# One attention mask on TensorE alone, and a fourth gate term on GpSimd

## The chip, the cores and the metric

The program runs on one core of a Trainium2 chip. The metric is the device time of one execution in microseconds, the median over several runs; a lower number is better. The core has five engines, each of which works through its own list of instructions in order and waits on semaphores: PE (TensorE, matrix products into PSUM banks), DVE (VectorE), ACT (ScalarE), POOL (GpSimd) and SP (SyncE, which here only issues DMAs).

## The reference

Four sequences of 512 tokens with 256 features pass through four layers, all in float32: a causal transformer block whose result is mixed with its input by one gate per sequence (layer 0), an adapter with an expert per sequence (layer 1), a feed-forward block with an expert per sequence (layer 2), and a transformer block with an attention bias and a mask (layer 3). Only two places matter here:

```python
# layer 0, g is one number per sequence
x2 = x1 + ff
return x + g * (x2 - x)
# layer 3, 16 heads, bias 4 x 16 x 512 x 512, mask 4 x 1 x 512 x 512
scores = jnp.einsum('bhqd,bhkd->bhqk', q / math.sqrt(HEAD_DIM), k)
scores = scores + attention_bias
scores = jnp.where(src_mask, -jnp.inf, scores.astype(jnp.float32))
probs = jax.nn.softmax(scores, axis=-1).astype(v.dtype)
```

## The kernel before, in words

**Units.** Attention runs eight times: four sequences in layer 0 (causal) and four in layer 3 (biased), in the order of ATTENTIONS. Each attention is cut into 64 units, one for a head and a tile of 128 queries, so there are 512 units, 256 of them biased. The attentions 3, 5, 6 and 7 are the biased ones (units 192 to 255 and 320 to 511).

**What a biased unit does.** PE multiplies queries and keys into one of two score banks (scores, L1643). If the unit's mask is on PE, a second product follows into the same bank: the identity times a 128x512 bf16 table that is -1e30 where a key is masked (L1647). DVE adds the bank and the bias in one instruction that also takes the row's maximum (maxima, L1357), ACT makes the exponentials and their sum (exponentials, L992), PE transposes the result in four pieces (turn, L1664), ACT or DVE copies it back (L1000, L1365), and PE multiplies it with the values (L1678). PE runs at most two units of scores ahead: the score matmul of unit U waits for the maximum of unit U-2.

**Bias and mask.** The bias of two units (a pair) comes with one DMA of 512 KB into a ring of six pairs (load_bias, L636), issued by SP. The mask of a tile of queries is loaded as bytes and turned into the -1e30 table on POOL, two instructions for each tile (mask_term, L944). One table of a sequence serves all heads, so there are four tables to an attention, and the one for a tile is made in POOL's list four ticks ahead of the first unit that uses it. PE's mask product waits for it (mask_neg).

**Who adds the mask.** The function mask_sides decides for each pair, from the planned PE load and the planned DVE load of the eight ticks around it. Where PE has little planned, the mask is a product on PE (ON_PE): 80 of the 128 pairs, 160 units. For the other 48 pairs, 96 units, POOL adds the table to the bias in place, in four pieces of 128x256 to a pair (mask_pair, L955); DVE's maxima then waits for POOL's four pieces (masked) in place of the DMA (bias_in). Nearly all of these 96 units lie beside feed-forward blocks.

**The order of the work.** A list EVENTS, written out by hand, says at which tick (one unit each) an engine does which step of the dense work: norms, projections, feed-forward (hidden L1551 and ff_out L1564 on PE, gelu L1045 on ACT, ff_add L1320 to L1326 on DVE) and so on. All engines walk the same ticks, each in its own list. POOL's list holds the reciprocal roots of the norms (inverse_root, L922 to L926), the mask steps above, and sums that prepare a residual (res_out, res_l0, res_l2, res_l3).

**The gate.** For the sequences in GATE_ON_POOL (0, 1, 2), res_l0 on POOL makes four passes over the four tiles of x1 (L882, L885, L890, L893), 16 instructions, after which ff_add on DVE is one instruction for each half (L1322). For sequence 3 POOL does the first two passes alone (res_l0_short), and ff_add is two instructions for each half (L1325, then L1326, with a wait between).

The lines that decide it:

```python
            sides.append(sum(load.get(t, 0) for t in range(U - 3, U + 5)) < 8 * PE_MASK_UNDER)
                    elif j % 2 == 0:
                        v.wait_ge(masked, PIECES * POOL_PAIRS[p])
                on_pe = l == 1 and ON_PE[bias_pair(U)]
                if on_pe:
                    pe.wait_ge(mask_neg, 2 * (NT * ATTENTIONS[a][0] + t + 1))
```

Of the kernel before, what the change touches and what calls it, by code (L numbers as in the profile page):

```python
# [37 lines left out]
UNITS = H * NT  # L38
# [5 lines left out]
BIAS_RING = 6  # L44
# [8 lines left out]
ALU = mybir.AluOpType  # L53
# [24 lines left out]
BIASED = {a: n for n, a in enumerate(a for a, (_, l) in enumerate(ATTENTIONS) if l == 1)}  # L78
# [12 lines left out]
EVENTS = []  # L91
SLOTS = 4
RSQRT_STEPS = 4 + 3 * 3
ROOT_ON_DVE = [(0, 0), (1, 0)]
GATE_ON_POOL = (0, 1, 2)


def at(tick, engine, step, *args):
# [3 lines left out]
def plan_norm(t, s, k):  # L102
# [16 lines left out]
    if k == 1:  # L119
        at(t + 6, "p", "res_l0" if s in GATE_ON_POOL else "res_l0_short", s)  # L120
    if k == 6:
# [208 lines left out]
def order(engine, step, key):  # L330
# [4 lines left out]
    for _, _, k in found:  # L335
# [21 lines left out]
V_LOAD = {"stats": 8, "rsqrt": 2, "apply": 9, "apply_late": 9, "feature_half": 7, "feature_cols": 4, "rest": 8, "lo": 8, "v": 8, "residual": 7,  # L357
          "ff_add": 8, "expert": 3, "up_add": 7}
# [9 lines left out]
def copy_sides():  # L368
# [7 lines left out]
    for U in range(ALL_UNITS):  # L376
# [8 lines left out]
        else:  # L385
# [7 lines left out]

PE_LOAD = {"turn_tokens": 9, "qk": 17, "v": 17, "project": 17, "hidden": 17, "ff_out": 34, "turn_expert": 2, "down": 9, "expert": 5,
           "up": 9}
PE_MASK_UNDER = 5


def mask_sides():

    load = {}
    for t, e, step, _ in EVENTS:
        if e == "pe":
            load[t] = load.get(t, 0) + PE_LOAD.get(step, 0)
        elif e[0] == "v":
            load[t] = load.get(t, 0) - V_LOAD.get(step, 0)
    sides = []
    for a in BIASED:
        for U in range(UNITS * a, UNITS * (a + 1), 2):
            sides.append(sum(load.get(t, 0) for t in range(U - 3, U + 5)) < 8 * PE_MASK_UNDER)  # L410
    return sides


ON_PE = mask_sides()
POOL_PAIRS = [n + 1 - sum(ON_PE[:n + 1]) for n in range(len(ON_PE))]

LOADS_A = 8
LOADS_V = 2
# [6 lines left out]
def build(nc, T, out):  # L425
    with ExitStack() as ctx:
# [3 lines left out]
        def sem(name):  # L430
            return ctx.enter_context(nc.semaphore(name))
# [41 lines left out]
        bias = sb("bias", [P, BIAS_RING, 2, S])  # L473
# [5 lines left out]
        negmask = sb("negmask", [P, NT, S], BF16)  # L479
# [59 lines left out]
        w1_in = sem("w1_in")  # L539
        w2_in = sem("w2_in")  # L540
        bias_in = [sem(f"bias_in{i}") for i in range(BIAS_RING)]
        masked = sem("masked")
        tok = [sem(f"tok{k}") for k in range(6)]
        t_psum = sem("t_psum")
        hT_a = sem("hT_a")
# [50 lines left out]
        def bias_pair(U):  # L596

            return (BIASED[U // UNITS] * UNITS + U % UNITS) // 2
# [151 lines left out]
        def _(pool):  # L750
# [127 lines left out]
            def res_l0(s):  # L878
# [7 lines left out]
                res_landed()  # L886
                if s not in GATE_ON_POOL:
                    return
# [57 lines left out]
                if m + 2 < NT * B:  # L946
                    mask_load(m + 2)

            def mask_pair(n, t):

                pool.wait_ge(bias_in[n % BIAS_RING], 16 * (n // BIAS_RING + 1))
                for i in range(PIECES):
                    keys = slice(i % 2 * PIECE, (i % 2 + 1) * PIECE)
                    b_n = bias[:, n % BIAS_RING, i // 2, keys]
                    pool.tensor_tensor(b_n, b_n, negmask[:, t, keys], ALU.add).then_inc(masked, 1)  # L955
                pool.wait_ge(masked, PIECES * POOL_PAIRS[n])

            for m in range(2):
                mask_load(m)
            steps, do = dense_steps("p"), {"res_l0": res_l0, "res_l0_short": res_l0, "res_out": res_out, "res_l2": res_l2, "ada_rows": ada_rows, "res_l3": res_l3, "res_l3_half": res_l3_half}  # L960
            for U in range(FIRST, LAST + 1):

                for step, args in steps.get(U, []):
                    if step == "inverse_root":
                        inverse_root(*args)
                V = U + MASK_AHEAD
                if 0 <= V < ALL_UNITS and V // UNITS in BIASED and V % 2 == 0:
                    a, _, c, t, e, j, _, _ = unit(V)
                    if e == 0 and j == 0 and (c, t) in ([(0, 0), (0, 1), (1, 2), (1, 3)] if a == LAST_ATT else [(0, x) for x in range(NT)]):
                        if BIASED[V // UNITS]:  # L970
                            before = max(x for x in BIASED if x < V // UNITS)
                            pool.wait_ge(s_psum, UNITS * before + UNITS // 2 + 2 * GH * (t + 1))
                        mask_term(NT * ATTENTIONS[V // UNITS][0] + t)
                    if not ON_PE[bias_pair(V)]:
                        mask_pair(bias_pair(V), t)
                for step, args in steps.get(U, []):
                    if step != "inverse_root":
                        do[step](*args)
# [131 lines left out]
        def _(v):  # L1110
# [232 lines left out]
            def maxima(U):  # L1343
                a, l, c, t, e, j, hd, n = unit(U)
                m = mrow[:, U % ROW_RING:U % ROW_RING + 1]
                if l == 0:
                    v.wait_ge(s_psum, U + 1)
                    v.tensor_reduce(m, score_bank[U % 2][:, 0:n], AX_X, ALU.max, negate=True).then_inc(max_done, 1)  # L1348
                else:
                    p = bias_pair(U)  # L1350
                    if j % 2 == 0 and ON_PE[p]:
                        v.wait_ge(bias_in[p % BIAS_RING], 16 * (p // BIAS_RING + 1))
                    elif j % 2 == 0:
                        v.wait_ge(masked, PIECES * POOL_PAIRS[p])
                    v.wait_ge(s_psum, U + 1)

                    v.tensor_tensor_reduce(out=prob_of(U), in0=score_bank[U % 2][:], in1=prob_of(U), scale=-1.0,  # L1357
                                           scalar=3e38, op0=ALU.add, op1=ALU.min, accum_out=m).then_inc(max_done, 1)
# [38 lines left out]
            for U in range(FIRST, max(LAST + 1, ALL_UNITS + NORM_AT + 1)):  # L1397
# [8 lines left out]
                V = U - SUM_AT  # L1406
                if 0 <= V < ALL_UNITS and V % BATCH == 0:
                    invert(V // BATCH)
                V = U - NORM_AT
# [10 lines left out]
        def _(pe):  # L1420
# [212 lines left out]
            def scores(U):  # L1633
                a, l, c, t, e, j, hd, n = unit(U)
                if U == 0:
                    pe.wait_ge(early_q_done, 4)
                    pe.wait_ge(early_k_done, 4)
                if U == 2 * HH or U % UNITS in ((0, BATCH) if a == LAST_ATT else (0, UNITS // 2)) and U:
                    pe.wait_ge(stack_in[hd // HH], 96 * (a + 1))
                if U >= 2:  # L1640
                    pe.wait_ge(p_done if unit(U - 2)[1] == 0 else max_done, U - 1)
                on_pe = l == 1 and ON_PE[bias_pair(U)]
                mm = pe.matmul(score_bank[U % 2][:, 0:n], qs[:, hd, t * P:(t + 1) * P], ks[:, hd, 0:n],  # L1643
                               start=True, stop=l == 1 and not on_pe)
                if on_pe:
                    pe.wait_ge(mask_neg, 2 * (NT * ATTENTIONS[a][0] + t + 1))
                    mm = pe.matmul(score_bank[U % 2][:], identb[:], negmask[:, t, :], start=False, stop=True)  # L1647
                if l == 0:
                    mm = pe.matmul(score_bank[U % 2][:, n - P:n], identb[:], causal[:], start=False, stop=True)  # L1649
                mm.then_inc(s_psum, 1)  # L1650
# [45 lines left out]
            for U in range(FIRST, max(LAST + 1, ALL_UNITS + NORM_AT + 1)):  # L1696
# [6 lines left out]
                V = U - VALUES_AT  # L1703
                if 0 <= V < ALL_UNITS and V % GH == 0:
                    values(V // GH)
                V = U - SPREAD_AT
# [13 lines left out]
UP_BANK = (2, 0)  # L1720
MASK_AHEAD = 4
RES_STEPS = {"res_l0": 4 * NT, "res_l0_short": 2 * NT, "res_l3_half": NT // 2}
PIECES = 4
PIECE = S // 2
CONST_IDENT = 2
CONSTS = CONST_IDENT + 8
# [32 lines left out]
```

## Time and profile before

| | |
|---|---|
| runs | 1099.62, 1099.99 and 1102.78 us, median 1099.99 us |
| profiled execution | 1096.47 us, span of its instructions 1094.7 us |
| granted TensorE clock, mean | 0.994 |
| PE busy | 990.5 us, 90% |
| DVE, ACT, POOL busy | 678.3 us (62%), 682.4 us (62%), 334.1 us (31%) |
| chain that ended last | PE 62%, DVE 14%, issue 10%, ACT 10%, DMA 2%, POOL 1% |

The profiled execution is one run, 3.5 us under the median of the others. "Busy" is the time in which an engine had at least one instruction running. Matmuls overlap: the next starts before the last one's end, so the time that a matmul costs PE is read from one start to the next, not from its duration. The chain is followed back from the last instruction, at each step to what released it; its shares tell which engine's work set the end. Where a row tells of idle time, the arrow names what ended it; "remote" stands where the trace has no instruction for the event.

### The profile page before, as it was taken

The page shows a single profiled execution, that of the slowest core. Times are in us where ns is not written, and L with a number is a line of the kernel's source. Part 1 is how long each engine was busy: PE and PEld are TensorE (multiplying, and loading weights), DVE is VectorE, ACT ScalarE, POOL GpSimd, SP SyncE. Part 2 cuts the span into 40 slices and gives each one's busy share as a digit, 9 for nine tenths or more (in the row PEclk, how much of TensorE's full clock was granted, in tenths as well). Part 3 has the DMA queues.
Part 4 walks back from the last instruction along what each step waited for, and adds up shares of the span by engine and source line. Part 5 has one row for each costly group of instructions (what it writes and reads, how often), then busy time and mean ns, then how long its engine had stood idle before and what let it go on. Part 6 is the DMA issues. An engine that isn't in the chain of part 4 may idle for free.

```text
span 1094.7 us, 22343 instructions
## 1 busy us (share of the span) xinstructions
PE 990.5 (90%) x7849; PEld 674.9 (62%) x7936; DVE 678.3 (62%) x1731; ACT 682.4 (62%) x1581; POOL 334.1 (31%) x546
## 2 busy tenths in 40 slices
PE   8878889898899999988889898899898999899898
PEld 6545557566556577566556476566576657657677
DVE  6778662737744747835773666755747764664761
ACT  4657564764675766765665656675666775665761
POOL 7410140201510751750220130550652353074101
PEclk9999999999999999999999999999999999999999
DMA  6898326024261644854734137568477477953610
GB/s 185 178 200 245 60 77 133 23 71 85 64 140 57 138 130 146 195 194 152 146 92 106 49 104 176 169 195 202 138 174 215 138 217 200 237 189 127 229 61 20
DMA packets 118385, 154.80 MB, mean 141 GB/s; under 512 B 12988, under 2 KB 80956, under 8 KB 118276
## 3 DMA queue, kind: packets, MB, share of 16 engines
q1 hardware_dynamic: 114196, 147.57, 50.5%
q0 software_dynamic: 1936, 3.97, 1.6%
q10 hardware_dynamic: 2144, 1.84, 0.5%
q8 instruction: 65, 1.06, 0.4%
q14 instruction: 44, 0.36, 0.1%
HBM read 134.47 MB, written 18.88 MB: 140 GB/s over the span
## 4 chain that ended last, share of the span: by engine, by line
PE 62%; DVE 14%; issue 10%; ACT 10%; DMA 2%; POOL 1%; SPq 0%; another core or an unknown queue 0%; DVEq 0%; ACTq 0%; POOLq 0%
PE bank L1564 14%; PE bank L1551 11%; PE bank L1664 10%; PE bank L1678 6%; PE bank L1509 5%; PE bank L1643 4%; DVE mrow L1348 3%; DVE bias L1357 3%; DMA bias<-in_fside_Bx16xSxS 2%; PE bank L1537 2%; PE bank L1522 2%; PE bank L1647 2%; ACT prob L989 2%; DVE pT L1365 2%; ACT pT L1000 2%
## 5 line engine op out<-in xcount | busy, mean ns | idle before, releaser
L992 ACT ACTIVATE bias<-bias,mrow 128x512 f32<-128x512 f32 x256 | 184.0, 719 | 186.5 <-DVE mrow L1357 184.9
L1357 DVE CUSTOM_DVE_ANT_0 bias<-bank,bias 128x512 f32<-128x512 f32 x256 | 175.4, 688 | 201.0 <-PE bank L1643 79.2
L989 ACT ACTIVATE prob<-bank,mrow 128x128 f32<-128x128 f32 (+3 forms) x256 | 134.8, 527 | 181.6 <-DVE mrow L1348 179.6
L1348 DVE TENSOR_REDUCE mrow<-bank 128x1 f32<-128x128 f32 (+3 forms) x256 | 124.2, 487 | 168.0 <-PE bank L1649 166.9
L922 POOL TENSOR_TENSOR norm_rows_t<-norm_rows_t,minus_half 128x4 f32<-128x4 f32 x23 | 23.8, 1033 | 595.2 <-DVE norm_rows_t L1219 595.1
L1664 PEld LDWEIGHTS bank<-ident,bias 128*128 128x128 f32 x1024 | 123.4, 141 | 92.5 <-ACT bias L992 33.6
L1664 PE MATMUL bank<-ident,bias 128*128 128x128 f32 x1024 | 154.8, 274 | 26.8 <-ACT pT L1000 23.0
L1643 PE MATMUL bank<-ks,qs 128*128 128x512 bf16 (+3 forms) x425 | 143.4, 338 | 30.7 <-ACT prob L989 27.6
L1551 PE MATMUL bank<-hT,w 128*128 128x512 f32 x352 | 165.1, 596 | 2.4 <-ACT gT L1045 1.6
L1564 PE MATMUL bank<-w,gT 128*128 128x256 f32 x704 | 160.4, 381 | 0.0
L1365 DVE COPY pT<-bank 128x512 f32<-128x512 f32 (+3 forms) x273 | 156.1, 572 | 2.6 <-PE bank L1664 1.6
L955 POOL TENSOR_TENSOR bias<-bias,negmask 128x256 f32<-128x256 f32 x192 | 126.8, 693 | 51.0 <-DMA bias<-in_fside_Bx16xSxS 48.8
L1564 PEld LDWEIGHTS bank<-w,gT 128*128 128x128 f32 x704 | 130.3, 190 | 18.1 <-issue 2.2
L1664 PE MATMUL bank<-ident,prob 128*128 128x128 f32 x640 | 116.5, 281 | 14.0 <-ACT pT L1000 9.1
L1000 ACT ACTIVATE pT<-bank 128x512 f32<-128x512 f32 (+3 forms) x239 | 122.8, 514 | 0.0
L1678 PE MATMUL bank<-pT,va 128*32 128x128 f32 x3328 | 118.6, 278 | 3.4 <-DVE ctxn L1384 2.0
L1643 PEld LDWEIGHTS bank<-ks,qs 128*128 128x128 bf16 x512 | 50.1, 98 | 105.1 <-ACT prob L989 56.9
L1678 PEld LDWEIGHTS bank<-pT,va 128*32 128x32 f32 x3328 | 83.8, 110 | 24.9 <-issue 21.5
L1664 PEld LDWEIGHTS bank<-ident,prob 128*128 128x128 f32 x640 | 70.5, 144 | 37.0 <-issue 24.2
L1551 PEld LDWEIGHTS bank<-hT,w 128*128 128x128 f32 x352 | 60.8, 190 | 52.3 <-issue 50.0
L1647 PE MATMUL bank<-negmask,identb 128*128 128x512 bf16 x160 | 60.6, 379 | 5.6 <-issue 2.4
L1649 PE MATMUL bank<-causal,identb 128*128 128x128 bf16 x256 | 57.0, 223 | 2.1 <-ACT prob L989 0.9
(181 smaller groups left out, 1233.3 us busy)
## 6 DMA issues: line engine op xcount, KB each, us to landing
bias<-in_fside_Bx16xSxS SPq DMA_DIRECT2D x128, 512.0 KB, 4.1
w<-in_L_cond_W SPq DMA_DIRECT2D x16, 1024.0 KB, 5.6
qs<-q_parts SPq DMA_DIRECT2D x30, 384.0 KB, 9.4
ks<-k_parts SPq DMA_DIRECT2D x30, 384.0 KB, 11.2
q_parts<-parts SPq DMA_DIRECT2D x80, 128.0 KB
k_parts<-parts SPq DMA_DIRECT2D x48, 128.0 KB
w<-in_L_cond_Wi SPq DMA_DIRECT2D x4, 1024.0 KB, 5.1
w<-in_L_cond_Wo SPq DMA_DIRECT2D x4, 1024.0 KB, 5.4
```

Of the source, the lines that this page charges most:

```text
L955: pool.tensor_tensor(b_n, b_n, negmask[:, t, keys], ALU.add).then_inc(masked, 1)
L989: act.activation(prob_of(U), score_bank[U % 2][:, 0:n], ACT.Exp, bias=mrow[:, U % ROW_RING:U % ROW_RING + 1], accum_out=rsum[:, U % ROW_RI ...
L992: act.activation(prob_of(U), prob_of(U), ACT.Exp, scale=-1.0, bias=mrow[:, U % ROW_RING:U % ROW_RING + 1], accum_out=rsum[:, U % ROW_RING: ...
L1000: act.activation(pT[:, U % PT_RING, 0:n // P, :], turn_bank[U % 2][:, 0:n].rearrange("p (k q) -> p k q", q=P), ACT.Identity).then_inc(pt_a, 1)
L1348: v.tensor_reduce(m, score_bank[U % 2][:, 0:n], AX_X, ALU.max, negate=True).then_inc(max_done, 1)
L1357: v.tensor_tensor_reduce(out=prob_of(U), in0=score_bank[U % 2][:], in1=prob_of(U), scale=-1.0, scalar=3e38, op0=ALU.add, op1=ALU.min, accu ...
L1365: v.tensor_copy(pT[:, U % PT_RING, 0:n // P, :], turn_bank[U % 2][:, 0:n].rearrange("p (k q) -> p k q", q=P)).then_inc(pt_v, 1)
L1551: mm = pe.matmul(dense_bank[FF_BANK[j]][:], w1[:, c, j * P:(j + 1) * P], hT[:, c, :], start=c == 0, stop=c == ND - 1)
L1564: mm = pe.matmul(dense_bank[FF_OUT_BANK[t // 2]][:, (t % 2) * D:(t % 2 + 1) * D], gT[:, j, t * P:(t + 1) * P], w2[:, j, :], start=j == 0, ...
L1643: mm = pe.matmul(score_bank[U % 2][:, 0:n], qs[:, hd, t * P:(t + 1) * P], ks[:, hd, 0:n], start=True, stop=l == 1 and not on_pe)
L1664: mm = pe.transpose(turn_bank[U % 2][:, k * P:(k + 1) * P], prob_of(U)[:, k * P:(k + 1) * P], ident[:])
L1678: mm = pe.matmul(ctx_bank[32 * j:32 * (j + 1), t % 2 * P:(t % 2 + 1) * P], v_h, pT[:, (GH * w + j) % PT_RING, k, :], start=e == 0 and k == ...
```

## The change

All 256 biased units now add the mask by a product on PE. The planner mask_sides, the lists ON_PE and POOL_PAIRS, the function mask_pair, its semaphore and its place in POOL's loop go; maxima on DVE waits for the bias's DMA for every pair. Sequence 3 joins GATE_ON_POOL, so that its res_l0 has 16 POOL instructions in place of 8 and its ff_add two DVE instructions in place of four.

```diff
-GATE_ON_POOL = (0, 1, 2)
+GATE_ON_POOL = (0, 1, 2, 3)
...
-ON_PE = mask_sides()
-POOL_PAIRS = [n + 1 - sum(ON_PE[:n + 1]) for n in range(len(ON_PE))]
...
-            def mask_pair(n, t):
-
-                pool.wait_ge(bias_in[n % BIAS_RING], 16 * (n // BIAS_RING + 1))
-                for i in range(PIECES):
-                    keys = slice(i % 2 * PIECE, (i % 2 + 1) * PIECE)
-                    b_n = bias[:, n % BIAS_RING, i // 2, keys]
-                    pool.tensor_tensor(b_n, b_n, negmask[:, t, keys], ALU.add).then_inc(masked, 1)
-                pool.wait_ge(masked, PIECES * POOL_PAIRS[n])
-
...
-                    if not ON_PE[bias_pair(V)]:
-                        mask_pair(bias_pair(V), t)
...
-                    if j % 2 == 0 and ON_PE[p]:
+                    if j % 2 == 0:
                         v.wait_ge(bias_in[p % BIAS_RING], 16 * (p // BIAS_RING + 1))
-                    elif j % 2 == 0:
-                        v.wait_ge(masked, PIECES * POOL_PAIRS[p])
                     v.wait_ge(s_psum, U + 1)
...
-                on_pe = l == 1 and ON_PE[bias_pair(U)]
+                on_pe = l == 1
```

## Rows read from the trace of the kernel before

**Rows 1.** The page's first section: each engine's busy time, share, instructions.
```profile
PE 990.5 (90%) x7849; PEld 674.9 (62%) x7936; DVE 678.3 (62%) x1731; ACT 682.4 (62%) x1581; POOL 334.1 (31%) x546
```

**Rows 2.** Busy time in the seven stretches where POOL adds the mask.
```profile
core 0: us, PE busy (x) PEld busy (x) DVE busy (x) ACT busy (x) POOL busy (x), PEclk, DMA share, GB/s
371.98:418.21 46.23, 45.86 (x320) 32.75 (x324) 22.15 (x55) 29.08 (x55) 25.11 (x38) 1.00 0.49 153
458.95:503.40 44.45, 41.49 (x304) 29.46 (x308) 20.66 (x49) 25.58 (x47) 19.52 (x30) 1.00 0.55 173
...
sum 268.83, PE 261.36 PEld 185.83 DVE 130.25 ACT 166.50 POOL 131.01; mean PE 37.34 PEld 26.55 DVE 18.61 ACT 23.79 POOL 18.72
```

**Rows 3.** The chain that ended last, 888 to 910 us, shares by line.
```profile
by line: PE bank L1551 54.5%; PE bank L1664 19.4%; PE bank L1678 13.8%; PE bank L1643 6.9%; PE bank L1564 5.8%; issue 0.5%
```

**Rows 4.** Groups: busy us, mean ns | idle us; then DVE's waits (us, times) before L1357.
```profile
L955 POOL TENSOR_TENSOR bias<-bias,negmask 128x256 f32<-128x256 f32 x192 | 126.8, 693 | 51.0 <-DMA bias<-in_fside_Bx16xSxS 48.8
L1647 PE MATMUL bank<-negmask,identb 128*128 128x512 bf16 x160 | 60.6, 379 | 5.6 <-issue 2.4 <-ACT prob L989 1.0 <-DVE pT L1365 0.6
...
  PE bank L1643: 79.2, 50
...
  remote: 49.5, 25
  POOL bias L955: 9.5, 5
```

**Rows 5.** Timeline of PE: start, duration, instruction, where a mask product stands.
```profile
755.21 0.38 PE L1643 MATMUL bank<-ks,qs 128*128 128x512 bf16 x1
755.43 0.38 PE L1647 MATMUL bank<-negmask,identb 128*128 128x512 bf16 x1
755.64 0.60 PE L1664 MATMUL bank<-ident,bias 128*128 128x128 f32 x4
```

**Rows 6.** Timelines of POOL and DVE around 470 us (in brackets idle before).
```profile
470.27 1.92 POOL L955 TENSOR_TENSOR bias<-bias,negmask 128x256 f32<-128x256 f32 x3 [7.06 <-DMA bias<-in_fside_Bx16xSxS]
...
472.85 0.69 DVE L1357 CUSTOM_DVE_ANT_0 bias<-bank,bias 128x512 f32<-128x512 f32 x1 [5.16 <-POOL bias L955]
```

**Rows 7.** Timeline of POOL: the gate passes of sequence 2; then sequence 3.
```profile
447.05 3.64 POOL L890 TENSOR_SCALAR x<-x,gate 128x256 f32<-128x256 f32 x4
450.78 3.98 POOL L893 TENSOR_TENSOR x<-x,xy 128x256 f32<-128x256 f32 x4
...
694.08 3.69 POOL L882 TENSOR_TENSOR x<-x,xy 128x256 f32<-128x256 f32 x4 [8.98 <-DVE h L1232]
697.84 2.78 POOL L885 TENSOR_TENSOR x<-x,b 128x256 f32<-128x256 f32 x4
700.71 1.78 POOL L944 TENSOR_SCALAR negmask<-maskraw 128x256 bf16<-128x256 uint8 x2
```

**Rows 8.** Timelines of PE, DVE and ACT at unit 344.
```profile
706.26 0.38 PE L1647 MATMUL bank<-negmask,identb 128*128 128x512 bf16 x1
...
706.78 0.69 DVE L1357 CUSTOM_DVE_ANT_0 bias<-bank,bias 128x512 f32<-128x512 f32 x1 [0.20 <-PE bank L1647]
...
708.52 0.71 ACT L992 ACTIVATE bias<-bias,mrow 128x512 f32<-128x512 f32 x1
```

**Rows 9.** Groups of the gate on DVE; timelines of DVE and, behind it, PE.
```profile
L1326 DVE SCALAR_TENSOR_TENSOR xy<-x,gate,xy 128x512 f32<-128x512 f32 x2 | 1.5, 751 | 0.1
L1325 DVE TENSOR_TENSOR x<-bank,x 128x512 f32<-128x512 f32 x2 | 1.4, 683 | 0.0
...
743.46 0.75 DVE L1326 SCALAR_TENSOR_TENSOR xy<-x,gate,xy 128x512 f32<-128x512 f32 x1
...
753.12 0.21 PE L1574 MATMUL bank<-ident,exp_w 64*64 64x64 f32 x1 [0.30 <-DVE xy L1326]
```

**Rows 10.** Two lines of DVE with two SBUF inputs: duration ns min/median/max.
```profile
L1248 DVE SCALAR_TENSOR_TENSOR xy<-xy,norm_rows_t,ln x16: 471/474/998, 210.0 to 780.3; 128x256 f32<-128x256 f32 x16
...
L1282 DVE TENSOR_TENSOR parts<-gT,parts x32: 681/693/1220, 16.8 to 883.5; 128x512 bf16<-128x512 f32 x32
```

More of the change, by code:

```diff
@@ L395 @@
            "up": 9}
[L396 to L411, printed above, removed]
-ON_PE = mask_sides()
-POOL_PAIRS = [n + 1 - sum(ON_PE[:n + 1]) for n in range(len(ON_PE))]
 LOADS_A = 8
@@ L541, in build @@
         bias_in = [sem(f"bias_in{i}") for i in range(BIAS_RING)]
-        masked = sem("masked")
         tok = [sem(f"tok{k}") for k in range(6)]
@@ L1722 @@
 RES_STEPS = {"res_l0": 4 * NT, "res_l0_short": 2 * NT, "res_l3_half": NT // 2}
-PIECES = 4
 PIECE = S // 2
```

## The prediction

> **What bounds the kernel now.** I read the page's engine shares first: PE is busy 90% of the span, DVE and ACT 62%, POOL 31% [rows 1]. An average says little, and the change touches only the 96 biased units whose mask is added on POOL, so the next view is the busy time in the stretches that hold them, seven windows of 268.83 us together, from the first score matmul of such a run of units to the first behind it [rows 2]. There PE is busy 261.36 us, 97%, which leaves 7.5 us of idle time; DVE is busy 130 us and ACT 166 us. Busy is not the same as full for PE, because matmuls overlap, so I looked at the chain of waits in one of these stretches: from 888 to 910 us it is PE's own work except for 0.5%, with the two lines of the feed-forward products, the transposes, the values and the score matmuls [rows 3]. There the time is the sum of what PE's instructions take from start to start. Outside the seven stretches the change adds nothing to PE, since those units have their mask there already.
>
> Then the question is whether POOL's masks hold anybody up now. POOL spends 126.8 us on 192 pieces, four to a pair, so 48 pairs or 96 units [rows 4]. The view of what DVE waits for before its maximum shows POOL five times, 9.5 us in all [rows 4]. "Remote", 25 times and 49.5 us, could be mistaken for POOL; but all 25 lie at units whose score matmul has no record in the trace (some matmul records are missing), and the score matmul is then what ended the wait, as in the 50 waits of 79.2 us that are named [rows 4]. So DVE waits for PE in these stretches, and hardly ever for the mask.
>
> **The change part by part.**
>
> *1. 96 more products on PE.* The price of one is read between starts, not from its 379 ns: a score matmul at 755.21, its mask product at 755.43, the transposes at 755.64, so the mask product pushes the transposes by 0.21 us; I use 0.216 us, which is what 512 columns take in such dense rows [rows 5]. Loading the identity hides behind the matmul ahead of it, as it does there. 96 x 0.216 = 20.7 us. Idle time of PE could take some of it: 7.5 us in all, of which 2.96 us lie in the one stretch from 458.95 on [rows 2]; that part is point 2. Of the other 4.5 us most are short waits for a copy behind DVE's maximum. The new product stands ahead of that maximum, so these waits move along with it and don't absorb it. I take 1.5 us as hidden, a third; the bounds are 0 and 4.5 us. So +19.2 us.
>
> *2. POOL's pieces go, and with them DVE's wait.* The one place where it is on the path is at 470 us: the bias lands, POOL starts at 470.27, and DVE's maximum starts at 472.85 after an idle time of 5.16 us [rows 6]. Without POOL DVE starts where POOL does, 2.6 us sooner. What is late next is PE, which had dense work beside most of DVE's wait: in the whole stretch it is idle 2.96 us [rows 2]. I count 2.0 us, two thirds of that, between 0 and 2.6. -2.0 us. The other waits for POOL are shorter, and PE is behind them.
>
> *3. Gate of sequence 3.* On DVE two adds of 0.683 us go, each with a semaphore's round trip, and the other two instructions stay at about 0.75 us [rows 9]. The first half is covered by ff_out on PE. Behind the second PE stands idle 0.30 us for DVE [rows 9], then goes on with transposes that need the same result. I count -0.5 us, between 0 and -1.4 us (both adds).
>
> *4. The same step on POOL's queue.* Eight instructions are added to sequence 3's res_l0. The same passes for sequence 2 took from 447.05 to 454.76, which with one gap ahead makes 7.8 us [rows 7]. What is queued behind them on POOL is the mask table of the last tile of queries in that attention: made from 700.71 to 702.49 now [rows 7], used by PE at 706.26, at unit 344 [rows 8]. With 7.8 us more it is ready at 710.3, and PE, in order, waits with the score bank half done: 4.0 us. How much of that is lost? Before, unit 344's maximum started at 706.78 and its exponentials at 708.52, because ACT was still busy with other steps [rows 8]. After: product at 710.3, maximum at 710.8, exponentials at 711.5, so 3.0 us later than 708.52, and the copies that PE needs next stand behind them on ACT. I take +2.9 us, between 0 (all of it swallowed by what follows) and 4.0. The gate's result itself is needed by the first half of ff_add, whose last instruction starts at 743.46 [rows 9], some 35 us later: no cost. No root of a norm stands behind it in that part of POOL's list. For the other tables the margin is unchanged.
>
> *5. The shared port.* DVE instructions that read two SBUF tensors take 471 to 480 ns or 681 to 693 ns at most places, but up to 998 and 1220 ns at others [rows 10], and the long ones all lie beside POOL's work. Counted in the timelines, 18 long ones lie beside L955 pieces. L1357, which reads one input from PSUM, doesn't change. Nearly all lie where PE is the bound, so I count -0.8 us; the bounds are 0 and 18 times the 0.52 us between 474 and 998, 9.4 us. The Trainium skill has this as a rule (SBUF — State Buffer, section "SBUF: two separate sides"): a DVE instruction with two SBUF inputs and a GpSimd instruction exclude each other for a whole instruction. The trace agrees in kind; by that rule alone DVE would get back all of the 9.4 us, and the sum would be 8.6 us lower than I make it. It speaks for the change, and stands in the rival of no change below.
>
> *6. Costed at nothing.* Semaphore waits that go from POOL and DVE: those waits were behind PE. Bias DMAs: same count, same issue points, and no mask piece is left to delay a use. POOL's freed 126.8 us: nobody waits for them.
>
> **The sum**: 19.2 - 2.0 - 0.5 + 2.9 - 0.8 = +18.8 us. Against the profiled execution's 1096.5 us that is 1115.3 us. The median of the runs is 3.5 us above it, at 1100.0; to that I add the same, 1118.8, and give 1118.
>
> **The rivals.**
>
> *Forecast, 0.91*: PE pays, 1107 to 1125.
>
> *No change, 0.05*: PE's idle time and the port give it back. All 7.5 us of idle time are used, DVE's 9.4 us are on the path, the gate saves 1.4 us and the late table costs nothing: 20.7 - 7.5 - 9.4 - 1.4 = +2.4, 1102.4 us. That is within 0.3% (3.3 us), about what a measurement of this kernel can tell from no change. For it speaks that the long instructions are real [rows 10]; against it, that DVE is busy less than half of these stretches [rows 2], so a shorter DVE instruction there mostly lengthens its wait for PE.
>
> *Faster, 0.04*: DVE's waits for POOL set the pace, not PE, and PE's 97% is drain time of overlapping matmuls with room for the products. Then the 9.5 us of waits for POOL and the 1.4 us of the gate come off: 1100.0 - 10.9 = 1089 us. It decides only if the true room on PE is over 20.7 us in these stretches, eight in a hundred, and the chain at 888 us, with next to no wait, leaves none.
>
> *The late table does more harm within the forecast*: it costs all 4.0 us, and nothing else is hidden: 20.7 + 4.0 = 24.7, 1124.7 us. It is the upper end of the range.
>
> That the change doesn't do what it says I can't see: no condition is left on the product.
>
> **How the numbers follow.** The predicted time is that of the forecast. The range goes from 1107, where all 7.5 us of idle time, half of the port's 9.4 us and the gate's 1.4 us are given back and the table's wait is hidden (20.7 - 7.5 - 4.7 - 1.4 = 7.1), to 1125, the upper bound; with the two other cases and a tail of the forecast about 0.17 lies outside. Slower by over 0.3%: 0.91, the forecast; within 0.3%: 0.05; faster: 0.04.
>
> **What would show it.** In the changed kernel's profile L1647 should have 256 products and PE some 20 us more of starts; the stretches beside the feed-forward blocks, matched by units, should each be longer by 0.2 us a unit, about 3.4 us for 16 units, but the one with the late bias by less, 1 to 2 us. PE should show one wait of 3 to 4 us for POOL's table at unit 344. DVE's wait for POOL before L1357 should be gone, and L1282 and L1248 be long only beside residual sums. Wrong would be: stretches of the same length with more products in them (room on PE), no wait at unit 344 (POOL faster or PE later than I take it), or a mask product that costs PE more than 0.22 us between starts.

## The result, and the profile after

The changed kernel takes 1114.78 us (median of 7 runs, 1111.12 to 1116.94), the kernel before 1099.99 us (7 runs, 1097.6 to 1108.48). The ratio is 1.0128 with a 95% interval of 1.0104 to 1.0152: 14.1 us slower, between 11.4 and 16.7. The prediction was 1118, 18 us slower.

The page's first section after, to set beside [rows 1]:

```profile
PE 1021.7 (92%) x8032; PEld 686.1 (62%) x8032; DVE 671.1 (60%) x1729; ACT 683.0 (61%) x1581; POOL 213.0 (19%) x362
```

POOL has lost 121 us and PE has gained 31 us. PE's figure is not like for like: the kernel before has records of 7849 matmuls for 7936 weight loads, so 87 matmuls are missing from its trace, and the changed kernel has all 8032. To see where the time came from I cut both traces at the same units: the start of the weight load for a unit's score matmul is the cut, and a stretch is named by its units. The seven stretches where POOL had added the mask, after (columns as in [rows 2]):

```profile
core 0: us, PE busy (x) PEld busy (x) DVE busy (x) ACT busy (x) POOL busy (x), PEclk, DMA share, GB/s
374.93:424.61 49.68, 49.68 (x340) 34.32 (x339) 22.15 (x55) 29.28 (x55) 7.48 (x11) 1.00 0.48 145
465.79:510.37 44.58, 44.58 (x325) 31.05 (x324) 19.37 (x48) 25.70 (x47) 0.00 (x0) 1.00 0.56 177
...
sum 283.31, PE 283.27 PEld 195.28 DVE 125.73 ACT 166.67 POOL 24.79; mean PE 40.47 PEld 27.90 DVE 17.96 ACT 23.81 POOL 3.54
```

Together they take 283.31 us against 268.83 [rows 2], +14.5 us. The first is 3.45 us longer for its 16 units, 0.216 us a unit and so exactly the price of the product; PE's idle time in it is zero now. The second, the one with the late bias, has grown by 0.1 us only. DVE's waits before its maximum, by what ended them (us, times), answer to [rows 4]:

```profile
  PE bank L1613: 222.1, 148
  DMA bias<-in_fside_Bx16xSxS: 2.6, 1
```

No wait for POOL is left; one wait of 2.6 us for the bias itself stands in place of 5.16 us at 470 us [rows 6]. At unit 344 the forecast wait is there (timeline of PE, answering to [rows 8]; start, duration, engine and line):

```profile
713.41 0.38 PE L1609 MATMUL bank<-ks,qs 128*128 128x512 bf16 x1
716.51 0.61 PE L1613 MATMUL bank<-negmask,identb 128*128 128x512 bf16 x1 [2.73 <-POOL negmask L923]
716.91 1.06 PE L1630 MATMUL bank<-ident,bias 128*128 128x128 f32 x4
```

What POOL did ahead of it (its timeline, answering to [rows 7]):

```profile
711.80 2.78 POOL L872 TENSOR_TENSOR x<-x,xy 128x256 f32<-128x256 f32 x4
714.68 1.78 POOL L923 TENSOR_SCALAR negmask<-maskraw 128x256 bf16<-128x256 uint8 x2
```

The wait is 2.73 us, not 4.0, since the last gate pass took 2.78 us here and not the 3.98 of sequence 2. But the product after it took 0.61 us in place of 0.38, and four transposes 1.06 in place of 0.60. The busy view of that moment says why, in its PEclk column: the clock was granted at half, 1.2 GHz.

```profile
715.90:719.30 3.40, 2.79 (x33) 2.21 (x37) 2.03 (x5) 1.37 (x4) 1.19 (x2) 0.50 0.07 22
```

So the stretch of units 320 to 346 takes 55.49 us, and before 51.64: 3.8 us. The profiled execution's span is 1115.2 us, 20.5 us over the kernel before, more than the runs say. Of that, 3.0 us arise in the first 192 units, which the change does not touch: two stretches there show mean clocks of 0.97, where the kernel before has 1.00 and 0.99. I put the 3.0 us down to that.

```profile
60.00:110.00 50.00, 40.67 (x441) 24.70 (x443) 40.69 (x102) 32.69 (x101) 5.24 (x10) 0.97 0.91 222
110.00:235.00 125.00, 112.02 (x818) 71.07 (x811) 72.63 (x173) 74.33 (x187) 23.35 (x34) 0.97 0.30 66
```

What is left, 17.4 us, I count as the change: 14.5 us in the seven stretches, 3.8 at units 320 to 346, -1.0 at units 362 to 378, and under 0.6 us in any other place.

### The profile page after: what moved, and what is told of

It reads as the page before. It is cut to its first block, busy times and chain, and to the rows that moved or that the text cites. A ratio compares the mean times of both kernels' runs of the same rounds, so it can differ in the third digit from the quotient of the medians.

```text
span 1115.2 us, 22390 instructions
## 1 busy us (share of the span) xinstructions
PE 1021.7 (92%) x8032; PEld 686.1 (62%) x8032; DVE 671.1 (60%) x1729; ACT 683.0 (61%) x1581; POOL 213.0 (19%) x362
## 4 chain that ended last, share of the span: by engine, by line
PE 70%; DVE 11%; ACT 9%; issue 8%; POOL 2%; DVEq 0%; ACTq 0%; POOLq 0%
PE bank L1530 14%; PE bank L1517 11%; PE bank L1630 11%; PE bank L1644 8%; PE bank L1609 6%; PE bank L1475 5%; PE bank L1613 4%; DVE mrow L1316 3%; PE bank L1503 2%; PE bank L1488 2%; DVE bias L1323 2%; ACT prob L957 2%; PE bank L1414 1%; ACT L957 1%; ACT pT L968 1%
## 5 line engine op out<-in xcount | busy, mean ns | idle before, releaser
L1609 PE MATMUL bank<-ks,qs 128*128 128x512 bf16 (+3 forms) x512 | 176.7, 345 | 33.2 <-ACT prob L957 30.1
L1613 PE MATMUL bank<-negmask,identb 128*128 128x512 bf16 x256 | 97.3, 380 | 2.7 <-POOL negmask L923 2.7
L1013 ACT ACTIVATE gT<-bank,b 128x512 f32<-128x512 f32 x88 | 54.4, 685 | 0.4
```

## The experiments

Twelve kernels were run, each beside runs of the kernel before on the same chip. Single runs of one kernel lie up to 15 us apart (the kernel before, beside e5 to e9: 1095.8 to 1110.77 us), and the medians of two kernels that differ by 2 us can't be told from each other. Stretches cut at the same units can: most that a variant doesn't touch repeat to 0.1 us, apart from places where the granted clock or a DMA differs. Medians of two variants can come from different chips; then the ratios are compared. The table has the runs, the seven stretches together, and three single stretches (us, from the profiled executions).

| kernel | median of runs | ratio to before (95%) | seven stretches | units 320-346 | 346-362 | 362-378 |
|---|---|---|---|---|---|---|
| before | 1099.99 | | 268.8 | 51.64 | 45.99 | 29.16 |
| changed | 1114.78 | 1.0128 (1.0104 to 1.0152) | 283.3 | 55.49 | 47.33 | 28.15 |
| e1 masks alone | 1114.87 | 1.0152 (1.0116 to 1.0188) | 285.2 | 51.64 | 48.92 | 28.16 |
| e2 gate alone | 1102.40 | 1.0023 (0.9997 to 1.0049) | 269.4 | 55.43 | 44.57 | 29.20 |
| e3 table first | 1116.97 | 1.0160 (1.0119 to 1.0201) | 284.2 | 51.63 | 48.32 | 28.16 |
| e4 no mask in the 96 | 1093.94 | 0.9951 (0.9932 to 0.9969) | 265.2 | 51.62 | 45.98 | 28.16 |
| e5 twice in the 96 | 1138.08 | 1.0359 (1.0341 to 1.0378) | 303.7 | 55.78 | 50.79 | 28.16 |
| e6 twice in the 160 | 1131.20 | 1.0313 (1.0291 to 1.0336) | 283.2 | 59.83 | 47.57 | 30.04 |
| e8 all on POOL | 1109.46 | 1.0095 (1.0066 to 1.0125) | 269.0 | 51.51 | 45.90 | 28.38 |
| e9 fewer on PE | 1101.17 | 1.0020 (1.0001 to 1.0039) | 267.3 | 50.76 | 45.90 | 29.12 |
| e10 patched | 1100.49 | 1.0005 (0.9979 to 1.0030) | 266.3 | 51.63 | 45.28 | 28.73 |
| e11 sorted anew | 1097.69 | 0.9983 (0.9963 to 1.0003) | 267.2 | 50.63 | 45.50 | 29.23 |
| e12 one ahead | 1092.19 | 0.9929 (0.9906 to 0.9952) | 267.2 | 49.69 | 45.50 | 29.22 |
| e13 busy wait | 1117.23 | 1.0152 (1.0123 to 1.0181) | 283.6 | 54.25 | 47.69 | 28.19 |

### The two halves of the change: e1 and e2

e1 is the changed kernel without the gate, e2 the kernel before with the gate alone.

```diff
# e1, against the changed kernel
-GATE_ON_POOL = (0, 1, 2, 3)
+GATE_ON_POOL = (0, 1, 2)
# e2, against the kernel before
-GATE_ON_POOL = (0, 1, 2)
+GATE_ON_POOL = (0, 1, 2, 3)
```

> All 256 biased units have their mask as a product on PE, but sequence 3 keeps its short gate step on POOL. Theory (the products cost PE 0.216 us each where PE is the bound, and the longer gate step makes one mask table late): the wait of PE for the table at unit 344 is gone, the stretch of units 320 to 346 takes 51.6 us as in the kernel before (55.5 in the changed one), the seven stretches beside the feed-forward blocks are together 14 to 17 us longer than before, and the whole is 15 to 17 us over the kernel before, within 2 us of the changed kernel, since the gate's gain on VectorE goes with its harm. Rival (the late table is most of the loss): over 5 us under the changed kernel. Rival (the wait at unit 344 has another cause than the gate): that stretch stays at 55 us.

> The kernel before with only the gate moved: sequence 3 has 16 instructions on POOL, the masks stay where they were. Theory: the table is ready some 7 us later, PE waits about 3 us at unit 344, of which 1 us is recovered right behind, and VectorE's shorter step gives 1 to 2 us back at the end of that feed-forward block: 0 to +2 us over the kernel before, with the stretch of units 320 to 346 at 54 to 56 us in place of 51.6. Rival (the table has room): that stretch stays at 51.6 us and the whole is 1 to 2 us faster.

In the stretches both came out as the theory has it. Without the gate on POOL the wait at unit 344 is gone (e1's timeline of PE: the mask product follows the score 0.22 us behind it):

```profile
710.53 0.38 PE L1609 MATMUL bank<-ks,qs 128*128 128x512 bf16 x1
710.75 0.38 PE L1613 MATMUL bank<-negmask,identb 128*128 128x512 bf16 x1
```

With the gate alone the wait is there to the hundredth (e2's timeline of PE):

```profile
713.71 0.39 PE L1647 MATMUL bank<-negmask,identb 128*128 128x512 bf16 x1 [2.73 <-POOL negmask L944]
```

and behind it the clock is at half (e2's busy view, PEclk 0.50):

```profile
715.00:718.40 3.40, 3.07 (x29) 2.29 (x22) 3.40 (x6) 2.00 (x5) 3.32 (x5) 0.50 0.24 72
```

So the wait comes from the gate's eight further instructions on POOL and from nothing else, and the products cost the same with or without it: the four stretches of the seven from unit 378 on take the same in e1 and in the changed kernel to 0.01 us. e1's runs are not below the changed kernel's; by the stretches it should be 1.5 to 2.5 us under it, which these runs can't show. e2's seven stretches hold 1.9 us at units 232 to 248 that I can only put down to a clock at half at 479 us in that execution. The two stretches from 320 to 362 together are 100.0 us in e2 and 97.6 in the kernel before: the late table less the gate's gain is 2.4 us there.

### The table moved in front of the gate: e3

```diff
-MASK_AHEAD = 4
+MASK_AHEAD = 8
```

> The changed kernel with the mask tables made eight ticks ahead in POOL's list in place of four, so that the one of unit 344 stands in front of the gate step. Theory: PE's wait at unit 344 goes, the stretch of units 320 to 346 is back at 51.6 us, the gate's gain stays: 2.5 to 3.5 us under the changed kernel, 13 to 15 us over the kernel before. Rival (the wait is hidden by what follows): no change against the changed kernel.

The stretch of units 320 to 346 is back at 51.63 us. The two stretches from 320 to 362 together take 99.95 us, against 102.82 in the changed kernel: the late table costs 2.9 us net, as the stretch behind it recovers 1.0 of the 3.8. Against e1, which has no late table either, the stretch of units 346 to 362 is 0.60 us shorter: that is the gate's gain. The whole was not faster in the runs (1116.97 us), so that half of the expectation is not shown; the profiled execution has 2.1 us more than the kernel before at units 214 to 232, where its clock was at half at 462 us, and 1.8 more at 438 to 466, where it was at half at 978 us.

### What POOL's masks cost: e4

In the 96 units neither POOL nor PE adds the mask; this part of the computation is left out.

```diff
-                    if not ON_PE[bias_pair(V)]:
-                        mask_pair(bias_pair(V), t)
...
-                    if j % 2 == 0 and ON_PE[p]:
+                    if j % 2 == 0:
                         v.wait_ge(bias_in[p % BIAS_RING], 16 * (p // BIAS_RING + 1))
-                    elif j % 2 == 0:
-                        v.wait_ge(masked, PIECES * POOL_PAIRS[p])
```

> The kernel before with the mask left out in the 96 units where POOL added it: neither POOL nor PE adds it there. Theory (POOL's masks cost the kernel before next to nothing but the one late bias at 470 us): 2 to 4 us under the kernel before, of which 2 to 3 us in the stretch of units 232 to 248, the six others each within 0.5 us. Rival (POOL's pieces hold VectorE up through the port that both share): every one of the seven stretches 0.5 to 2 us shorter, together 9 to 12 us.

The seven stretches, with the second (the late bias) and the sum:

```profile
461.75:502.88 41.13, 40.87 (x304) 29.49 (x308) 19.05 (x47) 25.57 (x47) 0.00 (x0) 1.00 0.52 178
...
sum 265.18, PE 260.72 PEld 185.87 DVE 127.14 ACT 166.07 POOL 24.57; mean PE 37.25 PEld 26.55 DVE 18.16 ACT 23.72 POOL 3.51
```

268.83 - 265.18 = 3.65 us, of which 3.3 at the late bias (44.45 to 41.13), 0.3 at units 378 to 384 and nothing in the rest: the theory, with the late bias a little dearer than expected. What that one wait of DVE cost is seen in the kernel before. ACT's exponentials start late behind the maximum, and behind them in its list stand a table load of 1.28 us and the gelu. PE waits for the maximum and then for that gelu, 2.70 us in all between 472.7 and 476.5 us with a short gap between; e4 has no such wait there (ACT's timeline, then PE's):

```profile
473.59 0.72 ACT L992 ACTIVATE bias<-bias,mrow 128x512 f32<-128x512 f32 x1 [4.72 <-DVE mrow L1357]
474.42 1.28 ACT L1045 ACT_TABLE_LOAD   x1
...
473.61 0.39 PE L1643 MATMUL bank<-ks,qs 128*128 128x512 bf16 x1 [0.87 <-DVE mrow L1357]
...
476.45 1.98 PE L1551 MATMUL bank<-hT,w 128*128 128x512 f32 x4 [1.57 <-ACT gT L1045]
```

But 1.0 us more went at units 362 to 378, outside the seven stretches, where no mask was changed. There DVE has a norm to apply. Before, two pairs of its instructions took 1.39 and 1.65 us with POOL's pieces for the coming units beside them, and PE waited for what they write (the kernel before's timelines of DVE, POOL and PE):

```profile
777.61 1.39 DVE L1248 SCALAR_TENSOR_TENSOR xy<-xy,norm_rows_t,ln 128x256 f32<-128x256 f32 x2
779.54 1.65 DVE L1248 SCALAR_TENSOR_TENSOR xy<-xy,norm_rows_t,ln 128x256 f32<-128x256 f32 x2
...
779.42 2.93 POOL L955 TENSOR_TENSOR bias<-bias,negmask 128x256 f32<-128x256 f32 x4 [1.10 <-DMA bias<-in_fside_Bx16xSxS]
...
781.25 0.44 PE L1448 MATMUL bank<-ident,xy 128*128 128x128 f32 x2 [0.38 <-DVE xy L1248]
```

In e4, and in the changed kernel too, each pair takes 0.88 (e4's timeline of DVE):

```profile
776.37 0.88 DVE L1246 SCALAR_TENSOR_TENSOR xy<-xy,norm_rows_t,ln 128x256 f32<-128x256 f32 x2
...
777.77 0.87 DVE L1246 SCALAR_TENSOR_TENSOR xy<-xy,norm_rows_t,ln 128x256 f32<-128x256 f32 x2
```

So the port is on the path in one place, worth 1.0 to 1.3 us; the rival's 9 to 12 us are ruled out. The runs are 4.9 per mille faster (5.4 us), between 3.4 and 7.5, a little more than the 3.7 us between the two profiled spans.

e1 and e4 differ, but for a wait, by the 96 products alone. e1's sum is

```profile
sum 285.21, PE 281.55 PEld 195.20 DVE 128.05 ACT 167.96 POOL 24.88; mean PE 40.22 PEld 27.89 DVE 18.29 ACT 23.99 POOL 3.55
```

so the products cost 285.21 - 265.18 = 20.0 us of the 20.7 they take on PE.

### A second product: e5 and e6

The changed kernel makes the product twice, in e5 in the 96 units, in e6 in the other 160.

```diff
-                    mm = pe.matmul(score_bank[U % 2][:], identb[:], negmask[:, t, :], start=False, stop=True)
+                    for last in (False, True) if not ON_PE[bias_pair(U)] else (True,):
+                        mm = pe.matmul(score_bank[U % 2][:], identb[:], negmask[:, t, :], start=False, stop=last)
```

(e6 has the condition the other way round; in both, mask_sides and ON_PE are put back to tell the units apart.)

> The changed kernel with the mask product made twice in the 96 units that POOL served before (the masked scores are then twice as low, which changes nothing in the result). Theory (PE is full beside the feed-forward blocks): each further product costs 0.216 us, 19 to 21 us over the changed kernel, the seven stretches 3.4 us longer for 16 units. Rival (PE's idle time took part of the first product and takes part of the second): under 15 us.

> The changed kernel with the mask product made twice in the other 160 units, those that had their mask on PE in the kernel before. There PE has idle time, 31 us in these 286 us. Theory (the product stands ahead of VectorE's maximum on the way of each unit, so idle time of PE doesn't hide it): more than half of 160 x 0.216 = 34.6 us, 17 to 34 us over the changed kernel. Rival (PE's idle time hides it, which is the reason for the mask's place there): under 10 us.

e5, the seven stretches:

```profile
sum 303.72, PE 301.34 PEld 204.63 DVE 125.66 ACT 167.47 POOL 24.97; mean PE 43.05 PEld 29.23 DVE 17.95 ACT 23.92 POOL 3.57
```

303.72 - 283.31 = 20.4 us, 0.213 us a product: PE is full there. The runs say more than the 19 to 21 us expected: the median lies 23.3 us over the changed kernel's, and by the two ratios to the kernel before it is 25. Why is open. In the other 160 units the picture is between theory and rival. The nine stretches that hold them take 345.69 us in e6 and 328.66 in the changed kernel (the last one cut at the end of the program):

```profile
sum 345.69, PE 321.57 PEld 218.72 DVE 230.06 ACT 218.58 POOL 74.79; mean PE 35.73 PEld 24.30 DVE 25.56 ACT 24.29 POOL 8.31
```

17.0 us, 0.11 us a product, half of its price. The runs say 16.4 us by the medians and 20 by the two ratios, so they don't fix it better. Part of the 17.0, up to 2 us, is a clock at half for 6.8 us behind the late table in e6. So PE's idle time hides about half there, though the product stands ahead of the maximum there too. If so, the kernel before might gain from a better place for the mask.

### More pairs on POOL: e8 and e9

```diff
# e8
-ON_PE = mask_sides()
+ON_PE = [False for _ in mask_sides()]
# e9
-PE_MASK_UNDER = 5
+PE_MASK_UNDER = 0
```

> The kernel before with no mask product on PE: POOL adds the mask of all 128 pairs, 512 pieces of about 0.67 us, 340 us of POOL beside its other work. Theory: in the stretches of short units POOL is late (2.7 us of pieces for a pair, against 2 x 1.3 to 1.8 us a pair takes there) and VectorE waits for it: the stretches of units 438 to 466 and 482 to 512 longer by 5 us or more each, the whole 0 to 30 us over the kernel before. Rival (the product is on the way of a unit and POOL's pieces are not): up to 25 us faster.

> The kernel before with the planner's threshold at 0 in place of 5: 38 pairs have the mask on PE in place of 80, POOL adds it for 90. Theory (a product costs 0.1 to 0.2 us also where PE has idle time, and POOL has time for most of these pairs): 2 to 15 us faster than the kernel before, lost again wherever POOL is late. Rival (the products are hidden there): no change, or slower by POOL's lateness and the port.

e8 is 9.5 per mille slower than the kernel before. DVE now waits 15 times and 28.1 us for POOL, and POOL is busy 34.40 of 36.04 us at units 448 to 466, 95%, where the stretch grew by 5.2 us. First e8's waits of DVE (us, times, longest):

```profile
DVE bias L1357 <- POOL bias L955: 28.1, 15, 5.9
```

Then its busy view of units 448 to 466, in which POOL stands fifth:

```profile
949.92:985.96 36.04, 26.80 (x271) 19.28 (x277) 23.64 (x63) 21.68 (x52) 34.40 (x55) 0.91 0.77 198
```

The clock is at 0.91 in that stretch, so part of the 5.2 us is the clock. At units 482 to 512 I had expected a loss of 5 us; it was 1.5. Another 3.5 us were lost at units 192 to 198 and 3.8 at 394 to 420. e9, with 90 pairs on POOL, is at 1.0020, and the expected gain did not come: 0.9 us at units 320 to 346, 2.0 at 232 to 248 and 1.8 from 482 on were gained, and 2.3 at 192 to 198, 2.1 at 214 to 232, 1.0 at 256 to 320 and 2.8 at 448 to 466 lost. At 192 to 198 and 214 to 232 its clock was at half (at 369.5 and 458.3 us).

### Repairs to the kernel before: e10, e11, e12

e10 takes the kernel before and adds the gate on POOL, the tables eight ticks ahead, and PE for the four late pairs; e11 also has the threshold at 0 and more pairs kept on PE. e12 is e11 with the tables ahead only in the second biased attention. In all three POOL's mask pieces stay four ticks ahead.

```diff
# e10, against the kernel before
+GATE_ON_POOL = (0, 1, 2, 3)
+LATE_PAIRS = (20, 21, 22, 23)
+TABLE_AHEAD = 8
+ON_PE = [side or n in LATE_PAIRS for n, side in enumerate(mask_sides())]
...
-                V = U + MASK_AHEAD
+                V = U + TABLE_AHEAD
# e11, against e10
+PE_MASK_UNDER = 0
+LATE_PAIRS = (0, 1, 2, 19, 20, 21, 22, 23, 44, 45, 94, 96, 97, 98, 99, 100, 101, 102, 103, 104)
# e12, against e11
+                V = U + (TABLE_AHEAD if (U + TABLE_AHEAD) // UNITS == 5 else MASK_AHEAD)
```

> The kernel before with three repairs that the earlier runs point to: the gate of sequence 3 on POOL, the mask tables made eight ticks ahead (so that none is late behind the gate), and the mask of pairs 20 to 23, where POOL was late behind the bias, as a product on PE. Theory: the gate saves 0.6 us, the stretch of units 232 to 248 loses 3.3 us of waits for 1.7 us of products, and PE has no wait at unit 344: 1.5 to 3 us under the kernel before, which the runs can hardly tell from no change but the stretches can. Rival (the late bias sets that stretch, not POOL): no gain in the stretch of units 232 to 248.

> The same three repairs, and the planner's threshold at 0 as in the run with 38 pairs on PE, but with the pairs where POOL was late or short of time there kept on PE (pairs 0 to 2, 19 to 23, 44, 45, 94 and 96 to 104). Theory: the gains of that run in the stretches of units 320 to 346, 394 to 420, 438 to 448 and 482 to 512 add up without its losses at 192 to 198 and 448 to 466: 4 to 7 us under the kernel before. Rival (POOL's further pieces cost elsewhere what they save): within 2 us of the run with the three repairs alone.

> The kernel with the pairs sorted anew, but only the mask tables of the second biased attention (units 320 to 383) are made eight ticks ahead; the others are made four ticks ahead as in the kernel before. Theory (with all tables ahead, POOL's pieces at 366 us fell on VectorE's norm, PE waited for it, and its clock fell to half): the stretch of units 192 to 198 is back at 9.5 us, and the whole is 4 to 6 us under the kernel before. Rival (that stretch is longer for another reason, the gate or the order of pairs): it stays at 12 us or more, and the whole within 3 us of the kernel before.

e10's repairs did what they should: 1.6 us less at units 232 to 248, 0.7 at 346 to 362, no wait at unit 344. But the runs show no gain (1.0005): units 192 to 198 took 12.50 us in place of 9.52, and 2.0 us more went at 214 to 232, behind a half clock at 459 us, and 1.6 at 438 to 466. With the table made earlier, POOL's next pieces start at 366.02 and fall on the second half of a norm on DVE; two pairs of instructions take 1.69 and 1.29 us in place of 0.87, PE waits for each of their tiles, and then its clock is at half. The pieces (e10's timeline of POOL):

```profile
366.02 6.13 POOL L956 TENSOR_TENSOR bias<-bias,negmask 128x256 f32<-128x256 f32 x8
```

The norm beside them (its timeline of DVE):

```profile
366.86 1.69 DVE L1250 SCALAR_TENSOR_TENSOR xy<-xy,norm_rows_t,ln 128x256 f32<-128x256 f32 x2
...
369.08 1.29 DVE L1250 SCALAR_TENSOR_TENSOR xy<-xy,norm_rows_t,ln 128x256 f32<-128x256 f32 x2
```

PE behind it (its timeline of PE), of several waits the longest one shown:

```profile
367.89 0.41 PE L1450 MATMUL bank<-ident,xy 128*128 128x128 f32 x2 [0.86 <-DVE xy L1250]
```

And the clock after that (its busy view):

```profile
369.90:373.30 3.40, 3.06 (x22) 1.98 (x24) 2.27 (x6) 1.86 (x6) 3.32 (x6) 0.50 1.05 130
```

By an estimate, the half clock alone is worth some 1.6 of these 3.0 us: e13 has one at 364 us without POOL's pieces beside it, and takes 10.98 us for these units, the changed kernel 9.41.

e11 has the same loss (12.76 us there) and came out 0.17% under the kernel before, within its interval of no change. e12 puts that table back to its old place: the stretch is 9.52 us again, 1.6 us are gained at units 232 to 248, 1.9 at 320 to 346 and 1.8 from 482 on, and the runs are at 0.9929 (0.9906 to 0.9952), 5 to 10 us faster than the kernel before, at or above the 4 to 6 expected. Between the profiled spans it is 5.9 us, with a mean clock of 0.997 in that execution against 0.994. This version is faster than both kernels:

```profile
span 1088.7 us, 22460 instructions
```

### The wait made busy: e13

```diff
-                mm = pe.matmul(score_bank[U % 2][:, 0:n], qs[:, hd, t * P:(t + 1) * P], ks[:, hd, 0:n],
-                               start=True, stop=l == 1 and not on_pe)
+                for again in range(12 if U == 344 else 0, -1, -1):
+                    mm = pe.matmul(score_bank[U % 2][:, 0:n], qs[:, hd, t * P:(t + 1) * P], ks[:, hd, 0:n],
+                                   start=True, stop=again > 0 or l == 1 and not on_pe)
```

> The changed kernel, but PE repeats the score matmul of unit 344 twelve times more (the last one counts), 2.6 us of work in place of most of its wait for the late mask table. The table is as late as in the changed kernel. Theory (the clock fell to half at 716 us because PE had stood idle for 2.7 us): no stretch at half clock there, the stretch of units 320 to 346 1 to 2 us shorter than the 55.5 us of the changed kernel. Rival (the clock falls there by chance, or for another reason): half clock from about 716 us on as in the changed kernel, the stretch at 55 us.

PE now repeats the score matmul 12 times in place of waiting, and waits 0.17 us for the same late table (e13's timeline of PE):

```profile
711.88 2.97 PE L1610 MATMUL bank<-ks,qs 128*128 128x512 bf16 x13
715.02 0.39 PE L1614 MATMUL bank<-negmask,identb 128*128 128x512 bf16 x1 [0.17 <-POOL negmask L923]
```

Its busy view of the 3.4 us behind that:

```profile
715.00:718.40 3.40, 3.24 (x45) 2.19 (x46) 2.84 (x6) 1.97 (x4) 0.63 (x1) 1.00 0.11 28
```

The clock stays whole, and units 320 to 346 take 54.25 us, 1.2 less than the changed kernel's 55.49, with the table just as late. So about 2.6 of the 3.8 us are the wait and 1.2 the clock, which fell where PE stood idle and not where it was kept busy. The runs don't show so small a gain.

## Why the prediction was right, point by point

The forecast was that PE pays, that nothing hides it, and that the gate makes a table late. The terms, predicted and measured:

| point | predicted | measured | from |
|---|---|---|---|
| 1, 96 products | +19.2 | +20.0 | e1 less e4 |
| 2, DVE's wait for POOL | -2.0 | -3.3 | e4, units 232 to 248 |
| 3, gate on DVE | -0.5 | -0.6 | e3 less e1, units 346 to 362 |
| 4, late table | +2.9 | +2.9 | changed less e3, units 320 to 362 |
| 5, port | -0.8 | -1.3 | e4, units 362 to 384 |
| sum | +18.8 | +17.7 | |

The sum of the measured terms, 17.7 us, is close to what the profile shows after its 3.0 us of clock are taken off, 17.4. The runs say 14.1, with the upper end of the interval at 16.7; I can't close the 1 us between. The prediction carried over the 3.5 us by which the kernel before's profiled execution lies under its median; the changed kernel's lies 2.2 us over its median. That offset belonged to the execution that was profiled, not to the kernel.

*Point 1* held: the product's price between starts is its price in a full stretch. Of the 1.5 us that I counted as hidden, 0.7 were. The idle time was smaller than I read it: about 1.9 of the 7.5 us lie at units whose score matmul has no record in that trace. I argued that the product, ahead of the maximum, moves PE's small waits along; no run shows that by itself, and e6 speaks against it as a rule. In the other 160 units, with idle time on PE, e6 shows half a price: what a product costs is read from its stretch.

*Point 2* was too small, and its bound of 2.6 us too. I bounded it by how much sooner DVE could start, and took two thirds of PE's idle time. In e4 nearly all of that idle time goes (PE's 2.95 us in the stretch become 0.25), since PE's second wait, 1.57 us for ACT's gelu, stood behind the same late maximum, and I had no term for ACT; where the rest of the 3.3 us comes from isn't shown. The stretch with the late bias, forecast to grow by 1 to 2 us, grew by 0.1.

*Point 4* is the right number from other parts. I had a wait of 4.0 us of which 2.9 are lost. It was a wait of 2.7 and a half clock behind it, 3.8 together, of which 1.0 is recovered. I had no term for the clock, so that the numbers agree is luck.

*Point 5* had the size nearly right and the reason wrong. I wrote that nearly all long instructions lie where PE is the bound. The ones that counted lie mostly at a norm outside the seven stretches, where PE waits for DVE, and e10 lost 3.0 us at another norm by the same collision and the half clock behind it. The Trainium skill's rule (SBUF — State Buffer, section "SBUF: two separate sides"), that a GpSimd instruction that reads SBUF and a DVE instruction with two SBUF inputs shut each other out for a whole instruction, agrees with 0.88 against 1.65 us for a pair. It does not fit every GpSimd instruction here: beside POOL's mask table (L944, from 365.95 us on in the kernel before) a norm's pair, started at 366.41 us, kept its 0.87 us. Its full price, 9.4 us by my bound, is not what it cost; e4 puts it at 1.3 us.

The rivals: PE has no room (e5), so the faster case was out; the port gave back 1.3 of 9.4 us, so the case of no change was out too.

## What to carry to other kernels

Where one engine is full from start to start, work moved onto it costs its whole price, and where it has gaps it can still cost half of it, as here: look at the stretches, not at the engine's share of the span. When a step grows on a side engine, look for what is queued behind it, and at what time that is used: eight more instructions on GpSimd made TensorE wait 2.7 us for one table. Before moving GpSimd's work in time, look at where VectorE has instructions with two SBUF inputs that somebody waits for.

## What the runs showed of the hardware that I had not expected

PE's granted clock fell to half, 1.2 GHz, at unit 344 in all four runs in which PE stood idle there for the late table: for 3.4 us from 715.9 us on in the changed kernel, from 715.0 in e2 and from 723.3 in e5, during an idle time of 2.73 us or up to 1.3 us behind it, and for 6.8 us from 717.6 in e6, during one of 2.31 us. It was whole there in every run without that wait, e13 among them. The Trainium skill (TensorE: Matmul & The Clock Gate, section “Part 1: The HAM clock gate (the "warmup" mystery)”) says that the clock follows how busy PE has been; e13, the same late table with a busy PE, agrees. So a wait in a full stretch can cost more than its length, here 1.2 us on 2.7.

It does not always do so. All fourteen kernels have an idle time of 2.07 to 2.08 us of PE near unit 260 (from 525.4 us on in the kernel before). In nine of them, the kernel before included, the clock fell to half during it or within 1.5 us behind it, and in e3, e4, e6, e11 and e12 it stayed whole. First the busy view of the 3.4 us behind it in the kernel before, then in e12:

```profile
528.70:532.10 3.40, 3.06 (x30) 1.97 (x25) 1.93 (x8) 2.08 (x10) 0.00 (x0) 0.51 1.12 202
...
525.90:529.30 3.40, 2.98 (x50) 2.28 (x50) 2.42 (x10) 2.55 (x13) 0.00 (x0) 1.00 1.10 215
```

The halves of the clock come at other places from one execution to the next, as in the first 192 units here, and go with the spread of single runs: of 67 runs of the kernel before, the 11 with a mean clock of 0.994 have a median of 1096.6 us, and the 15 with 0.989 one of 1101.2 us.
